# First attention of a two-layer transformer: the parts of q and k split by TensorE and ScalarE instead of VectorE, ScalarE and GpSimd

## The chip, the cores and the metric

The kernel runs on one core of a Trainium2 chip. The metric is the device time of one execution in microseconds, lower is better. A core has five engines with queues of their own: TensorE (PE in the profile) multiplies matrices, VectorE (DVE), ScalarE (ACT) and GpSimd (POOL) work element by element, and SyncE (SP) issues transfers here. They meet only through semaphores.

## What is computed

Two transformer layers over x of shape 2 x 512 x 256: softmax attention, a mixture of experts, linear attention, a second mixture of experts. The change lies in the first attention, with 16 heads of 16 dimensions:

```python
q = (x @ Wq.T + bq).reshape(B, S, NH, HD).transpose(0, 2, 1, 3)
k = (x @ Wk.T + bk).reshape(B, S, NH, HD).transpose(0, 2, 1, 3)
v = (x @ Wv.T + bv).reshape(B, S, NH, HD).transpose(0, 2, 1, 3)
scores = jnp.einsum('bhqd,bhkd->bhqk', q, k) / np.sqrt(HD).astype(jnp.float32)
probs = jax.nn.softmax(scores, axis=-1)
ctx = jnp.einsum('bhqk,bhkd->bhqd', probs, v)
```

where x is the normalised input, B = 2, S = 512. All is float32.

## The kernel before

**Three parts.** To keep nearly float32 accuracy with bf16 products, q and k are each written as a sum of three bf16 parts: the value rounded, what it leaves rounded, and what that leaves rounded. There are eight blocks i = 0..7 of 128 rows x 512 tokens (proj_key: q or k, batch b, half m of the heads). project(i) (L1371) makes block i in a PSUM bank by two float32 products, each of which the trace shows as two passes. ScalarE's first_part(i) (L749) adds the bias and rounds into PC (part 1). VectorE's remainder(i) (L989) writes RES = PSUM + bias - part 1 and frees the bank. ScalarE's second_part(i) (L759) rounds RES (part 2). GpSimd's third_part(i) (L614) writes RES - part 2 (part 3). PC holds four blocks, RES two, so remainder(i) waits for third_part(i-2), and first_part and third_part of i >= 4 wait for the moves of i-4.

**Moves.** SyncE copies the parts into the tiles QP and KP, where the six combinations of parts lie one below another in 96 partitions: six DMAs of 128 KB per block (move_part, L500). move_pair(i) (L507) issues the twelve of blocks i and i+1 in the order first parts of both, second and third of i, second and third of i+1. Pairs 0 and 2 are issued at the start, pair 4 behind the negated maxima of unit 0, pair 6 behind those of unit 1.

**The loop.** A unit u is four heads of one batch; eight units of four quarters each run as one loop over q (L1428). Quarter q holds: four products for the row maxima of unit q // 4 (maxima, L1425), reduced by VectorE from three banks in rotation (L1023); from quarter 7 on four score products (L1459) of the unit seven quarters behind, ScalarE's exponentials (L790), and one quarter later the product with v (L1478). Beside these, quarters 0 and 1 hold the v products of the second batch, quarters 2 to 5 hold project(4) to project(7), half of each after each two maxima, and quarters 3 to 6 the splitting of blocks 4 to 7. When a unit's maxima are complete VectorE negates and splits them in four small steps (NM, L1035 to L1038); TensorE transposes NM one quarter later into bank 7 (L1465), ScalarE copies that to NMT (L797), and three small DMAs (L540) put it in QP, where that unit's scores need it (wait on negmax_loaded, L1454). Bank 7 is also that of project(7), which therefore waits for the copy of NMT(0).

**SyncE's queue** is in program order: in quarter 4 NMT(0) and pair 4; in quarter 8 NMT(1) and pair 6; from quarter 10 on two pieces per quarter of the next stage's weights (L518) and of zeroed rows (L521), each quarter's pieces ahead of its NMT.

**GpSimd's queue** is also in program order: identity, constants, third parts of 0 to 3, two clears of rows of KP (L625, needed by the scores of quarter 7), index constants, third parts of 4 to 7, then the addition of the output bias to the rows of x (L669).

Of the kernel before, what the change touches and what calls it, by code (L numbers as in the profile page):

```python
# [24 lines left out]
P = 128  # L25
# [147 lines left out]
def plan():  # L173
# [5 lines left out]
    for kt in range(KT):  # L179
        u.add(("xt", 0, 1, kt))  # L180
    for pr in range(2):
        u.add(("v", 0, pr), 4 + pr)
    for q in range(NQ):
        w = quarter_of(q)
        if "max" in w:
# [76 lines left out]
def two_layers(nc, d):  # L262
    uses = plan()
    ctx = ExitStack()
    with ctx:
# [3 lines left out]
        def sem(name):  # L269
            return ctx.enter_context(nc.semaphore(name))  # L270
# [17 lines left out]
        def part(region, at, *shape, dt=F32):  # L288
            n = 1
            for s in shape:  # L290
                n *= s
            words = n // 2 if dt == BF16 else n
            v = region[:, at:at + words]
            if dt != F32:
                v = v.bitcast(dt)
            if len(shape) == 2:
                v = v.rearrange("p (a b) -> p a b", a=shape[0])
            elif len(shape) == 3:
                v = v.rearrange("p (a b c) -> p a b c", a=shape[0], b=shape[1])
            return v  # L300
# [10 lines left out]
        bv_row = part(R2, 7424, H)  # L311
        bo_row = part(R2, 7680, H)
        PC = part(R3, 0, 4, 3 * S, dt=BF16)
        RES = part(R3, 3072, 2, S)
        HS = part(R3, 0, MS, S)
        SSG = part(R3, 3072, 2, S)
        PD = part(R3, 0, 2, NH * P)
# [31 lines left out]

        identity = sb("identity", [P, P])  # L350
        identity_bf = sb("identity_bf", [P, P], BF16)
        ones_bf = sb("ones_bf", [P, P], BF16)
        before_bf = sb("before_bf", [P, P], BF16)
        diff = sb("diff", [P, P])
# [63 lines left out]
        xn_done = sem("xn_done")  # L418
        part1_done = sem("part1_done")
        part2_done = sem("part2_done")  # L420
        part3_done = sem("part3_done")
        parts_moved = sems("parts_moved", 8)
        bias_added = sem("bias_added")
        negmax_done = sem("negmax_done")
# [51 lines left out]
        def _(sp):  # L476
# [22 lines left out]

            def move_part(i, k):  # L500
                qk, b, m = proj_key(i)
                sp.wait_ge((part1_done, part2_done, part3_done)[k], i + 1)
                for g in groups[qk][k]:
                    sp.dma_start((QP, KP)[qk][b][HD * g:HD * g + HD, HP * m:HP * m + HP, :],  # L504
                                 PC[:, i % 4, S * k:S * k + S]).then_inc(parts_moved[i], 16)
# [88 lines left out]
        def _(pool):  # L594
# [11 lines left out]
                            pattern=[[-1, P]], channel_multiplier=1).then_inc(consts, 1)  # L606
            pool.wait_ge(consts, 1)
            g.tensor_copy(identity_bf[:], identity[:]).then_inc(consts, 1)
            link(g.memset(blank[:], 0.0))
            g.memset(blank[:, ROW - 1:ROW], 4.0 * B * S).then_inc(consts, 1)  # L610
            g.memset(eps[:], 1e-5).then_inc(consts, 1)
            g.memset(part(R2, 0, T * VS), 1.0).then_inc(consts, 1)

            def third_part(i):  # L614
                pool.wait_ge(part2_done, i + 1)
                if i >= 4:
                    pool.wait_ge(parts_moved[i - 4], 96)
                g.tensor_tensor(PC[:, i % 4, 2 * S:3 * S], RES[:, i % 2, :], PC[:, i % 4, S:2 * S],
                                ALU.subtract).then_inc(part3_done, 1)

            for i in range(4):
                third_part(i)
            pool.wait_ge(part3_done, 4)
            for b in range(B):
                g.memset(KP[b][KR:KR + 3, :, :].rearrange("p h t -> p (h t)").bitcast(F32), TWO_ONES)\  # L625
                    .then_inc(consts, 1)
# [32 lines left out]
            pool.wait_ge(in_small, 16 * 4)  # L659
            g.tensor_scalar(nslopes_row[:], slopes_row[:], -1.0, None, ALU.mult).then_inc(iotas, 1)  # L660
            g.tensor_scalar(nslopes_col[:], slopes_col[:], -1.0, None, ALU.mult).then_inc(iotas, 1)
            for i in range(4, 8):
                third_part(i)

            pool.wait_ge(in_rows0, 32)
            for b in range(B):
                pool.wait_ge(xn_done, TB * (b + 1))
# [53 lines left out]
        def _(act):  # L721
# [34 lines left out]
                s.activation(PC[:, i % 4, 0:S], ps[:, bank, :], ACT.Identity, bias=bias_col[:, qk, m:m + 1])\  # L756
                    .then_inc(part1_done, 1)

            def second_part(i):  # L759
                wait_drained(act, ("qk", i))  # L760
                s.activation(PC[:, i % 4, S:2 * S], RES[:, i % 2, :], ACT.Copy).then_inc(part2_done, 1)

            norm_sqrt(0, 0)
            take_xt(0, 0)
            norm_sqrt(0, 1)
            for i in range(4):
                first_part(i)
                if i:
                    second_part(i - 1)
            second_part(3)  # L770
            take_xt(0, 1)
            s.activation(unread[:], eps[:], ACT.Exp)
            for q in range(NQ):
                w = quarter_of(q)
                if "split" in w:
                    second_part(w["split"])
                if "project" in w:
                    first_part(w["project"])
                if "score" in w:
# [152 lines left out]
        def _(dve):  # L932
# [53 lines left out]
                for pr in range(2):  # L986
                    scale_rows(n, 1, pr)

            def remainder(i):  # L989

                qk, b, m = proj_key(i)
                dve.wait_ge(part1_done, i + 1)
                if i >= 2:
                    dve.wait_ge(part3_done, i - 1)
                bank, _ = uses.at["qk", i]
                v.scalar_tensor_tensor(RES[:, i % 2, :], ps[:, bank, :], bias_col[:, qk, m:m + 1],
                                       PC[:, i % 4, 0:S], ALU.add, ALU.subtract).then_inc(drained[bank], 1)

            def take_v(b, pr):
                bank = wait_filled(dve, ("v", b, pr))  # L1000
                if (b, pr) == (0, 0):
# [7 lines left out]

            for b in range(B):  # L1010
                normalise(0, b)
            dve.wait_ge(in_bias, 16)
            for i in range(4):
                remainder(i)
            for pr in range(2):
                take_v(0, pr)
            for q in range(NQ):
# [5 lines left out]
                        v.reduce_max(MX[:, u, h, qt:qt + 1], ps[:, bank, :], AX.X).then_inc(drained[bank], 1)  # L1023
                if "v" in w:
                    take_v(*w["v"])
                if "split" in w:
                    remainder(w["split"])
                if "max" in w and qt == 3:

                    mx = MX[:, u, :, :].rearrange("p h q -> p (h q)")  # L1030
# [310 lines left out]
        def _(pe):  # L1341
# [29 lines left out]
            def project(i, kts=range(KT)):  # L1371
# [9 lines left out]
                if kts[-1] == KT - 1:  # L1381
                    ins.then_inc(filled[bank], 1)

            def token_products(key, b, pr, src, w, es=range(2)):

                if es[0] == 0:
                    wait_free(pe, key)
                bank, _ = uses.at[key]
                for e in es:
                    t = TB * b + 2 * pr + e  # L1390
                    ins = product(ps[:, bank, H * e:H * e + H], [(src[:, kt, tok(t)], w[kt]) for kt in range(KT)])
                if es[-1] == 1:
                    ins.then_inc(filled[bank], 1)
# [10 lines left out]
            transposes(0, 0)  # L1404
            for kt in range(KT):
                wait_drained(pe, ("xt", 0, 0, kt))
            for i in range(4):
                project(i)
            transposes(0, 1)
            def project_v(b, pr, es=range(2)):  # L1410
                if pr == 0 and es[0] == 0:
                    pe.wait_ge(in_w[2], 16)
                    for kt in range(KT):
                        wait_drained(pe, ("xt", 0, b, kt))
                token_products(("v", b, pr), b, pr, XT, w0(2, slice(0, H)), es)

            for pr in range(2):
                project_v(0, pr)

            def maxima(u, qt, heads):  # L1420

# [6 lines left out]
            for q in range(NQ):  # L1428
                w = quarter_of(q)
                if "max" in w:  # L1430
                    u, qt = w["max"]
                    b, g = divmod(u, 4)
                    if qt == 0 and g % 2 == 0:
                        for i in (4 * b + g, 4 * b + g + 1):
                            pe.wait_ge(parts_moved[i], 96)
                    if "score" in w:
                        maxima(u, qt, (0,))
                    else:

                        for half in range(2):  # L1440
                            maxima(u, qt, (2 * half, 2 * half + 1))
                            if "v" in w:
                                project_v(*w["v"], (half,))
                            elif "project" in w:
                                project(w["project"], (half,))
                            elif q == LAG - 1:
                                keep_warm(("s", 0, 0, 0), 14)
# [384 lines left out]
```

## Time and profile before

| | us |
|---|---|
| timed runs, median of 3 (lowest, highest) | 486.91 (485.61, 487.85) |
| profiled execution | 484.76 |
| its span | 483.0 |
| TensorE busy | 435.9 (90%) |
| VectorE busy | 245.3 (51%) |
| ScalarE busy | 170.2 (35%) |
| GpSimd busy | 91.7 (19%) |

Times in the views count from the start of the span. A row of a timeline gives start, duration, engine, line of the kernel, operation, written tile <- read tiles, form, count, and in brackets how long the engine was idle ahead of it and what ended that. Names of tiles in the big regions R1 to R4 all show as R. The six DMAs of a block show as R<-R, the negated maxima as R<-NMT. SPq is SyncE's queue: its durations are those of issuing, not of the transfer. In windows the DMA share is the mean busy share of the 16 DMA engines (it can read a little over 1), and PEclk, the column ahead of it, is the granted clock of TensorE as a share of 2.4 GHz.

### The profile page before, as it was taken

Reading aid. Unit: us, or ns where it says so; the run is one execution under the profiler, and the core shown is the slowest. Engines: PE = TensorE matmul, PEld = TensorE weight load, DVE = VectorE, ACT = ScalarE, POOL = GpSimd, SP = SyncE. Lnnn points to the kernel's source line nnn. Section 1 sums busy time; section 2 is a strip of 40 time slices with the busy share of each in tenths; the row PEclk is TensorE's granted clock in tenths of the full one; section 3 lists DMA queues with packets and bytes.
Section 4 is the critical chain, followed back from the end, with each engine's and each line's share of the span. In section 5 each row is a group of like instructions: output and inputs, shape, how many; then the busy total and the mean of one; then the engine's idle time right before and its main releaser. Section 6 shows DMA issues by size and latency. Waiting matters only on the chain.

```text
span 483.0 us, 6782 instructions
## 1 busy us (share of the span) xinstructions
PE 435.9 (90%) x2287; PEld 252.0 (52%) x2287; DVE 245.3 (51%) x552; ACT 170.2 (35%) x351; POOL 91.7 (19%) x102
## 2 busy tenths in 40 slices
PE   6677599899899899799999998989989899999994
PEld 4442222233422374276777756565857656666663
DVE  5358978688494245413222207785685613333332
ACT  3502456577478832102343382323003021111110
POOL 2751500000000000750000037530000421111112
PEclk9979979899999998799999999999999999999998
DMA  6992989665370000535997123180000163221000
GB/s 198 118 117 27 111 98 246 231 224 174 134 263 3 2 0 1 174 112 164 325 322 264 56 88 99 44 355 4 1 1 1 73 229 97 68 58 43 12 17 0
DMA packets 33408, 55.01 MB, mean 114 GB/s; under 512 B 5469, under 2 KB 22111, under 8 KB 33248
## 3 DMA queue, kind: packets, MB, share of 16 engines
q1 hardware_dynamic: 30480, 47.23, 36.7%
q0 software_dynamic: 2896, 7.36, 4.5%
q8 instruction: 20, 0.33, 0.3%
q14 instruction: 12, 0.10, 0.1%
HBM read 32.55 MB, written 16.54 MB: 102 GB/s over the span
## 4 chain that ended last, share of the span: by engine, by line
PE 74%; DVE 13%; issue 4%; DMA 4%; ACT 3%; SPq 1%; POOLq 0%; POOL 0%; DVEq 0%; ACTq 0%
PE ps L1364 49%; PE ps L1478 5%; DVE MX L1023 5%; PE ps L1459 4%; PE ps L1425 4%; PE ps L1580 2%; DMA R<-NMT 2%; PE ps L1550 2%; PE ps L1674 2%; DMA R<-R 1%; PE ps L1697 1%; PE ps L1350 1%; SPq L504 1%; PE ps L1486 1%; PE ps L1693 1%
## 5 line engine op out<-in xcount | busy, mean ns | idle before, releaser
L1364 PE MATMUL ps<-R 128*128 (+1 forms) x520 | 155.9, 444 | 2.2 <-DVE R L1229 1.8
L1364 PEld LDWEIGHTS ps<-R 128*128 128x128 f32 x520 | 94.0, 190 | 37.9 <-issue 26.4
L1023 DVE TENSOR_REDUCE MX<-ps 128x1 f32<-128x512 f32 x128 | 79.9, 683 | 21.8 <-PE ps L1425 21.8
L790 ACT ACTIVATE R<-ps 128x512 f32<-128x512 f32 x128 | 67.3, 604 | 33.1 <-PE ps L1459 32.9
L1182 DVE TENSOR_TENSOR R<-ps,R 128x176 f32<-128x176 f32 (+1 forms) x38 | 18.2, 480 | 90.0 <-PE ps L1364 49.7
L1425 PE MATMUL ps<-R 96*128 96x512 bf16 x128 | 49.8, 403 | 14.0 <-issue 7.1
L681 POOL DMA_INDIRECT sorted_x<-rows_all,slot x24 | 24.1, 1002 | 178.1 <-DVE slot L1145 171.4
L1459 PE MATMUL ps<-R 99*128 99x512 bf16 x128 | 47.2, 394 | 3.6 <-DMA R<-NMT 2.9
L1364 PE MATMUL ps<-XT,R 128*128 128x512 f32 x88 | 43.6, 652 | 3.2 <-DVE R L1229 3.2
L860 ACT ACTIVATE R<-ps 128x176 f32<-128x176 f32 (+1 forms) x38 | 16.3, 428 | 65.2 <-PE ps L1364 65.2
L1425 PEld LDWEIGHTS ps<-R 96*128 96x128 bf16 x128 | 12.7, 100 | 50.2 <-issue 24.9
L1478 PE MATMUL ps<-R 128*32 128x512 f32 x256 | 35.3, 624 | 0.6 <-ACT R L790 0.6
L1364 PEld LDWEIGHTS ps<-XT,R 128*128 128x128 f32 x88 | 18.1, 209 | 25.1 <-issue 21.0
L690 POOL DMA_INDIRECT R<-sorted_y,slot x16 | 15.4, 962 | 75.9 <-DMA sorted_y<-R 71.3
L714 POOL DMA_INDIRECT out<-R,target x15 | 14.8, 985 | 72.8 <-DVE R L1197 67.0
L848 ACT ACTIVATE R<-ps 128x256 f32<-128x256 f32 x38 | 14.4, 381 | 32.1 <-PE ps L1550 19.0
L1364 PE MATMUL ps<-W,XT 128*128 128x256 f32 x96 | 24.2, 400 | 0.9 <-DVE rows_all L949 0.9
L1283 DVE TENSOR_TENSOR R<-ps,R 128x2048 f32<-128x2048 f32 x8 | 18.3, 2288 | 7.9 <-PE ps L1674 7.9
L1364 PEld LDWEIGHTS ps<-W,XT 128*128 128x128 f32 x96 | 19.0, 202 | 5.9 <-issue 2.1
L1459 PEld LDWEIGHTS ps<-R 99*128 99x128 bf16 x128 | 12.4, 100 | 18.5 <-issue 5.6
L1187 DVE COPY R<-ps 128x256 f32<-128x256 f32 (+1 forms) x38 | 19.9, 524 | 0.4 <-PE ps L1580 0.4
L1229 DVE TENSOR_TENSOR R<-ps,R 128x512 f32<-128x512 f32 (+1 forms) x12 | 8.0, 688 | 20.8 <-ACT R L840 11.3
(195 smaller groups left out, 471.9 us busy)
## 6 DMA issues: line engine op xcount, KB each, us to landing
R<-in_ffn SPq DMA_DIRECT2D x16, 512.0 KB, 5.0
R<-in_ffn SPq DMA_DIRECT2D x20, 352.0 KB, 5.3
R<-R SPq DMA_DIRECT2D x48, 128.0 KB, 6.9
sorted_x<-blank SPq DMA_DIRECT2D x8, 514.0 KB, 4.0
R<-in_gate SPq DMA_DIRECT2D x1, 4096.0 KB, 14.9
R<-sorted_x SPq DMA_DIRECT2D x15, 257.0 KB, 2.9
sorted_x<-blank SPq DMA_DIRECT2D x12, 256.0 KB, 2.5
R<-sorted_x SPq DMA_DIRECT2D x23, 128.0 KB, 3.5
```

The costliest lines, as they stand in the source:

```text
L681: g.indirect_dma_start(sorted_x[n], bass.IndirectOffsetOnAxis(ap=slot[:, k, t:t + 1], axis=0), rows_all[:, t, 0:(H, ROW)[n]], None).then_i ...
L690: g.indirect_dma_start(bufs0[6][:, i, :], None, sorted_y, bass.IndirectOffsetOnAxis(ap=slot[:, k, t:t + 1], axis=0))\
L790: s.activation(PT[:, i % NPT, :], ps[:, bank, :], ACT.Exp, scale=1.0 / HD ** 0.5)\
L860: ins = s.activation(sg[:, j % 2, :], ps[:, bank, 0:hw], ACT.Silu)
L1023: v.reduce_max(MX[:, u, h, qt:qt + 1], ps[:, bank, :], AX.X).then_inc(drained[bank], 1)
L1182: v.tensor_tensor(hh[:, j % 2, 0:hw], up, sg[:, j % 2, 0:hw], ALU.mult).then_inc(drained[bank], 1)
L1187: v.tensor_copy(ht[:, j % 2, 0:w], ps[:, bank, 0:w]).then_inc(drained[bank], 1)
L1283: v.tensor_tensor(PD[:, n % 2, :], ps[:, 0:SCORE_BANKS, :].rearrange("p k i -> p (k i)"), DT.rearrange("p h i -> p (h i)"), ALU.mult).then ...
L1364: ins = t_.matmul(out, lhsT, rhs, start=n == 0, stop=n == len(pairs) - 1, **kw)
L1425: t_.matmul(ps[:, bank, :], QP[b][0:KR, 4 * g + h, tok(qt)], KP[b][0:KR, 4 * g + h, :], start=True, stop=True).then_inc(filled[bank], 1)
L1459: t_.matmul(ps[:, bank, :], KP[b][0:KR + 3, 4 * g + h, tok(kt)], QP[b][0:KR + 3, 4 * g + h, :], start=True, stop=True).then_inc(filled[ban ...
L1478: ins = t_.matmul(ps[32 * h:32 * h + 32, 6, :], VA[:, TB * b + kt, col:col + 32], PT[:, (16 * u + 4 * kt + h) % NPT, :], start=kt == 0, st ...
```

## The change

The remainder and its successor are made inside the PSUM bank: TensorE adds to it the product of minus the identity (bf16) with the part just made, so ScalarE can round the next part straight from the bank, with the same bias. RES, remainder, second_part and third_part go. A bank is freed by ScalarE's reading of the third part; SyncE and GpSimd wait for that. In the loop, take_off(i, 0) comes after the first two maxima of its quarter and take_off(i, 1) after the other two, each ahead of half a projection. At the start the projections 0 and 1 come first, and the subtractions are laid between later work by hand; v(0, 0) and v(0, 1) move from banks 4 and 5 to banks 0 and 1.

```diff
     for pr in range(2):
-        u.add(("v", 0, pr), 4 + pr)
+        u.add(("v", 0, pr), pr)
...
-                sp.wait_ge((part1_done, part2_done, part3_done)[k], i + 1)
+                if k < 2:
+                    sp.wait_ge((part1_done, part2_done)[k], i + 1)
+                else:
+                    wait_drained(sp, ("qk", i))
...
             g.tensor_copy(identity_bf[:], identity[:]).then_inc(consts, 1)
+            g.tensor_scalar(minus_bf[:], identity[:], -1.0, None, ALU.mult).then_inc(minus_made, 1)
...
-            for i in range(4):
-                third_part(i)
-            pool.wait_ge(part3_done, 4)
+            wait_drained(pool, ("qk", 3))
+            pool.wait_ge(consts, 5)
...
-            for i in range(4, 8):
-                third_part(i)
-
             pool.wait_ge(in_rows0, 32)
...
-            def second_part(i):
-                wait_drained(act, ("qk", i))
-                s.activation(PC[:, i % 4, S:2 * S], RES[:, i % 2, :], ACT.Copy).then_inc(part2_done, 1)
+            def next_part(i, k):
+
+                qk, b, m = proj_key(i)
+                act.wait_ge(taken_off[k - 1], i + 1)
+                bank, _ = uses.at["qk", i]
+                ins = s.activation(PC[:, i % 4, S * k:S * k + S], ps[:, bank, :], ACT.Identity,
+                                   bias=bias_col[:, qk, m:m + 1])
+                if k == 1:
+                    ins.then_inc(part2_done, 1)
+                else:
+                    ins.then_inc(drained[bank], 1)
...
-            for i in range(4):
-                first_part(i)
-                if i:
-                    second_part(i - 1)
-            second_part(3)
+            first_part(0)
+            first_part(1)
+            for k in (1, 2):
+                for i in range(2):
+                    next_part(i, k)
+            first_part(2)
+            first_part(3)
+            for k in (1, 2):
+                for i in range(2, 4):
+                    next_part(i, k)
             take_xt(0, 1)
...
                 if "split" in w:
-                    second_part(w["split"])
+                    for k in (1, 2):
+                        next_part(w["split"], k)
...
-            dve.wait_ge(in_bias, 16)
-            for i in range(4):
-                remainder(i)
...
-                if "split" in w:
-                    remainder(w["split"])
...
+            def take_off(i, k):
+
+                bank, _ = uses.at["qk", i]
+                pe.wait_ge((part1_done, part2_done)[k], i + 1)
+                t_.matmul(ps[:, bank, :], minus_bf[:], PC[:, i % 4, S * k:S * k + S], start=False, stop=True,
+                          skip_group_check=True).then_inc(taken_off[k], 1)
...
-            for i in range(4):
-                project(i)
+            project(0)
+            project(1)
+            pe.wait_ge(minus_made, 1)
+            take_off(0, 0)
+            project(2, (0,))
+            take_off(1, 0)
+            project(2, (1,))
+            take_off(0, 1)
+            take_off(1, 1)
+            project(3)
             transposes(0, 1)
+            take_off(2, 0)
+            take_off(3, 0)
...
-            for pr in range(2):
-                project_v(0, pr)
+            project_v(0, 0)
+            take_off(2, 1)
+            take_off(3, 1)
+            project_v(0, 1)
...
                             maxima(u, qt, (2 * half, 2 * half + 1))
+                            if "split" in w:
+                                take_off(w["split"], half)
```

## Rows read from the trace of the kernel before

**Rows 1.** timeline of TensorE: start, us, engine, line, operation, tiles, form, count [idle before <-releaser]

```profile
27.50 1.01 PE L1425 MATMUL ps<-R 96*128 96x512 bf16 x2 [7.05 <-issue]
...
37.10 1.02 PE L1380 MATMUL ps<-XT,W 128*128 128x512 f32 x2
...
37.97 0.60 PE L1425 MATMUL ps<-R 96*128 96x512 bf16 x2
...
46.97 1.10 PE L1380 MATMUL ps<-XT,W 128*128 128x512 f32 x2 [1.98 <-ACT NMT L797]
...
60.58 0.61 PE L1425 MATMUL ps<-R 96*128 96x512 bf16 x1 [4.21 <-DVE MX L1023]
...
67.73 0.39 PE L1425 MATMUL ps<-R 96*128 96x512 bf16 x1
...
70.58 0.39 PE L1425 MATMUL ps<-R 96*128 96x512 bf16 x1
...
86.47 0.42 PE L1459 MATMUL ps<-R 99*128 99x512 bf16 x1 [2.95 <-DMA R<-NMT]
...
90.72 0.39 PE L1425 MATMUL ps<-R 96*128 96x512 bf16 x1
```

**Rows 2.** windows: stretch, busy us by engine, granted clock, DMA share, GB/s

```profile
25.20:32.00 6.80, 4.50 (x11) 3.08 (x12) 2.58 (x4) 0.00 (x0) 5.68 (x20) 0.51 1.15 114
...
59.40:66.10 6.70, 5.52 (x17) 1.33 (x18) 4.33 (x10) 1.88 (x4) 0.07 (x1) 0.50 0.60 73
...
86.70:90.00 3.30, 3.30 (x11) 0.94 (x13) 2.25 (x5) 2.30 (x4) 0.00 (x0) 0.50 0.38 145
```

**Rows 3.** page, chain that ended last, by line

```profile
PE ps L1364 49%; PE ps L1478 5%; DVE MX L1023 5%; PE ps L1459 4%; PE ps L1425 4%; PE ps L1580 2%; DMA R<-NMT 2%; PE ps L1550 2%; PE ps L1674 2%; DMA R<-R 1%; PE ps L1697 1%; PE ps L1350 1%; SPq L504 1%; PE ps L1486 1%; PE ps L1693 1%
```

**Rows 4.** timeline of SyncE: start, us, line, what it issues, count

```profile
11.78 15.59 SPq L504 DMA_DIRECT2D R<-R  x24
...
48.79 7.74 SPq L504 DMA_DIRECT2D R<-R  x12
...
62.43 1.81 SPq L540 DMA_DIRECT2D R<-NMT  x3
64.29 7.71 SPq L504 DMA_DIRECT2D R<-R  x12
```

**Rows 5.** windows with the DMA share as the last number but one

```profile
41.00:50.00 9.00, 6.22 (x25) 2.42 (x24) 7.20 (x16) 2.57 (x5) 2.30 (x2) 1.00 0.01 2
62.40:66.00 3.60, 3.60 (x14) 0.88 (x7) 1.39 (x3) 1.03 (x3) 0.00 (x0) 0.50 0.15 33
66.00:86.40 20.40, 17.34 (x97) 5.08 (x95) 15.63 (x29) 12.44 (x25) 0.52 (x1) 0.99 1.08 222
```

**Rows 6.** view of line L504: moves issued at 48.79, then at 55.92

```profile
DMA to landing us min/median/max: 3.3/3.3/3.3
...
DMA to landing us min/median/max: 8.1/8.1/8.1
```

**Rows 7.** timeline of ScalarE

```profile
38.16 0.69 ACT L756 ACTIVATE R<-ps,bias_col 128x512 bf16<-128x512 f32 x1 [17.28 <-PE ps L1380]
```

**Rows 8.** timeline of VectorE

```profile
41.58 0.17 DVE L1035 TENSOR_SCALAR NM<-MX 128x16 bf16<-128x16 f32 x1
...
44.68 0.74 DVE L996 SCALAR_TENSOR_TENSOR R<-ps,bias_col,R 128x512 f32<-128x512 f32 x1
...
53.23 2.48 DVE L1023 TENSOR_REDUCE MX<-ps 128x1 f32<-128x512 f32 x4
55.74 1.63 DVE L1035 TENSOR_SCALAR NM<-MX 128x16 bf16<-128x16 f32 x1
57.41 2.10 DVE L1036 SCALAR_TENSOR_TENSOR nres<-MX,NM 128x16 f32<-128x16 f32 x1
```

**Rows 9.** timeline of GpSimd

```profile
29.41 0.56 POOL L652 TENSOR_SCALAR diff<-diff 128x128 f32<-128x128 f32 x1
...
55.17 4.30 POOL L669 TENSOR_TENSOR rows_all<-rows_all,R 128x1024 f32<-128x1024 f32 x2
```

More of the change, by code:

```diff
@@ L313, in two_layers @@
         PC = part(R3, 0, 4, 3 * S, dt=BF16)
-        RES = part(R3, 3072, 2, S)
         HS = part(R3, 0, MS, S)
@@ L351, in two_layers @@
         identity_bf = sb("identity_bf", [P, P], BF16)
+        minus_bf = sb("minus_bf", [P, P], BF16)
         ones_bf = sb("ones_bf", [P, P], BF16)
@@ L420, in two_layers @@
         part2_done = sem("part2_done")
-        part3_done = sem("part3_done")
+        minus_made = sem("minus_made")
+        taken_off = sems("taken_off", 2)
         parts_moved = sems("parts_moved", 8)
@@ L612, in _ @@
             g.memset(part(R2, 0, T * VS), 1.0).then_inc(consts, 1)
[L614 to L619, printed above, removed]
-            for i in range(4):
-                third_part(i)
-            pool.wait_ge(part3_done, 4)
+            wait_drained(pool, ("qk", 3))
+            pool.wait_ge(consts, 5)
             for b in range(B):
@@ L987, in normalise_pairs @@
                     scale_rows(n, 1, pr)
[L989 to L997, printed above, removed]
             def take_v(b, pr):
```

## Prediction

> **What bounds the kernel now.** The change lies in the first attention, so I read the first 90 us. The timeline of TensorE comes first and tells where it paused and for what [rows 1]. The first products of q and k (L1425) start at 27.50. At 46.97 project(7) had waited 1.98 us for the copy of NMT, which frees bank 7. At 60.58 a pause of 4.21 us ends; it waited for VectorE. At 86.47 a pause of 2.95 us ends; it waited for the landing of the third block of negated maxima, NMT(2). After the long pauses the granted clock was at its lower level, 1.2 GHz, from 25.2 to 32.0, 59.4 to 66.1 and 86.7 to 90.0 [rows 2]. In the page's chain by line the landings of NMT have 2% of the span, some 9 us, and TensorE's f32 products (L1364), all of the later stages, 49% [rows 3].
>
> The SyncE timeline [rows 4] and the DMA shares [rows 5] explain why that small DMA takes so long. The order of issue is fixed by the code: NMT(0), the moves of the parts of 4 and 5, NMT(1), those of 6 and 7, two weight pieces for each of quarters 10 to 12, NMT(2). A dozen moves takes 7.7 us to issue, and longer to transfer: the first of the dozen of 48.79 landed after 3.3 us, at 52.1, its last, issued at 55.92, after 8.1, at 64.0 [rows 6], a step of (64.0 - 52.1) / 11 = 1.08 us. The DMA engines lie idle from 41 to 50 and nearly so from 62.4 to 66; from 66 to 86.4 they are full without a break. So the landing of NMT(2), 86.43, is the start of the last dozen plus 20 us of transfers, and the compute engines change it only by letting that dozen start sooner. It is issued from 64.29, behind NMT(1), whose copy ends just before 62.43.
>
> **First projections (9 to 27.5 us).** First parts 0 and 1 are made by the same work as before, and SyncE issues its first move at 11.78 either way. Then TensorE gets eight subtractions. Such a product (128 rows of bf16, 512 columns) stands nowhere in the trace. Below it is bounded by L1425, 0.39 us recorded for one and 0.60 for two, so started every 0.22 or less; above by one pass of the f32 projections, two of which are recorded as 1.02, some 0.43 apart once the same tail is taken off [rows 1]. I take 0.22, the row of equal type and width: 8 x 0.22 = 1.8 us, at most 3.4. ScalarE makes a part from PSUM in 0.69 us (L756) [rows 7]; it now makes all three. By hand, with these: the second part of 0 is ready at 14.0, its third at 15.8, and the third of 1 at 16.4; TensorE does project(3), transposes, subtractions of 2 and 3, and the v products until 22.3 (before 20.45, where its pause began). SyncE comes to the third part of 0 at 17.0 and of 1 at 19.0, and all parts of 2 and 3 (last at 22) are asked for after 23. SyncE's 24 issues end 15.59 us after 11.78, while 24 moves of 1.08 take 26: the queue is always behind, so this stage costs and gains nothing, and 27.50 stays. If the cover were gone, each us of lateness would move all that follows. The products v(0, .) are kept in banks 0 and 1; their takers end by 23.5, before bank 0 is wanted. The extra GpSimd operation for minus the identity takes 0.56 us by the nearest operation of its kind and size (L652) [rows 9]; it sits before eps, which ScalarE needs only once VectorE has the moments. I take 0, hidden by the load of x and the moments; uncovered it would cost its 0.56. GpSimd's two clears of KP wait for the last part of 3 and start near 22, when the last part is made, and are needed at 52, as quarter 7 begins.
>
> **Quarters 3 to 6 (38 to 52 us), where i = 4 to 7 are split.** VectorE loses four remainders of 0.74 us (L996) that stand on the chain [rows 8], and the stall of 1.98 us, since ScalarE's copy of NMT(0) no longer queues behind a remainder. In their place comes a round trip. From the end of a projection: 0.04 to ScalarE (38.12 to 38.16) [rows 1, 7], 0.69 for the first part, and back by an estimate of 0.10 (46.82 to 46.97 below is 0.15), with only 0.44 of two maxima to cover it. Per quarter TensorE then needs 0.2 (tail of the last product) + 0.04 + 0.69 + 0.10, then 0.22 subtraction, 0.86 half a projection (two passes), 0.44 two maxima, 0.22 and 0.86 again: 3.6 us; VectorE needs only 2.5 for four maxima, so TensorE with ScalarE becomes the bound here. Quarter 3 starts at 37.97, quarter 4 ends at 45.2, first part 6 at 46.1 and the copy of NMT(0) at 46.3. Before it ended at 46.82: the dozen of 48.79 less 1.86 for three NMT issues, as from 62.43 to 64.29, and 0.1 for the hand-off [rows 4]. That is **0.5 us earlier**. Quarter 7 starts near 52.3, and its four maxima are reduced by 55.0 against 55.7. This part itself is almost an exchange of one bound for another.
>
> **GpSimd's bias addition (L669).** In program order it followed the third parts of 4 to 7, so it ran from 55.17 for 4.30 us [rows 9], and in that time two small VectorE operations between SBUF tiles took 1.63 and 2.10 us instead of 0.17 [rows 8]. That is the pause before 60.58. Without third parts it runs right behind the constants, 33.5 to 37.8, when VectorE reduces maxima from PSUM. The four reduces of 53.23 to 55.71 kept to 2.48 us, 0.62 each, though GpSimd began its addition under the last of them [rows 8, 9], so I cost the overlap at 0; the other bound, a reduce held for all of it, is 4.3. NM(1) is then ready at 55.8 against 59.9, and TensorE ends quarter 8 at 58.1. Before, its maximum of that quarter waited until 60.58 and the clock was low behind it; quarter 10 began at 67.73. With 2.85 a quarter it now begins at 61.0, 6.7 us earlier.
> The Trainium skill (SBUF — State Buffer, Who interferes with whom) has the pair of ports shared by VectorE and GpSimd as an exclusive lock that concerns fast-mode operations and those with two SBUF inputs, and never a reduce on this chip. By that rule the overlap costs 0, the 4.3 us falls away and the sum is the same. The trace agrees where it can: 1.63 and 2.10 against an unchanged 2.48.
>
> **What is late next.** NMT(1) is copied at 57.8 instead of 62.4, so SyncE has issued it and begins on the parts of 6 and 7 at 59.7, while the previous dozen still moves. That dozen starts 0.5 us earlier and ends at 63.5. The next follows without the hole: its last move lands at 63.5 + 0.2 + 12 x 1.08 = 76.7. Before, it was 64.29 + 3.3 + 11 x 1.08 = 79.5. The six pieces and NMT(2) add the same 6.9 us: 83.6 against 86.43. **This gate gives 2.9 us** (0.5 + 2.4). TensorE is there at about 77 instead of 83.5 and waits over 6 us: more than half of its lead is lost. After it the chain is made of TensorE's products, which take no time from the first attention, and with 2% for NMT in all there is no room for a second such gate [rows 3]: what follows moves along.
>
> **The clock.** It was low for 4.5, 5.5 and 3.5 us after work resumed [rows 1, 2]. With a pause of 6 instead of 3 us at the last gate I expect some 5 us. The stretch from 86.47 to 90.72 took 4.25 instead of 2.85 us with 3.3 us low, which is 0.4 lost per us: 0.5 us, bounds 0 and 1.4. The low stretch after 60 goes, but its gain is inside the waiting. Before 27.5 the pause falls from 7.05 to 5.2 us; I keep the low stretch there, and if it did not come, quarter 0 would be 2 us faster and the gate with it.
> Sum: 2.9 - 0.5 = 2.4 us. The profiled execution of 484.76 becomes 482.4. It lies 2.15 under the median of the timed runs, 486.91, from which the same saving gives **484.5 us**.
>
> **Rivals.**
> A, the forecast: gate at about 83.6, 484.5, own range 483.2 to 485.7. For it: the full DMA share from 66 to 86.4. Chance 0.50.
> B, more: the queue itself moves earlier, since the clock holds after the shorter pause before 27.5; 2 us more, 482.3. Against: it fell after pauses of 4.2 and 3 us. Chance 0.19.
> C, nothing measurable: hand-offs cost 0.2 us more each (two per quarter, NMT(0) 0.8 later, so the gate gives 2.1) and the clock takes 1.4: 486.2. Chance 0.19.
> D, slower: GpSimd's addition at 33.5 to 37.8 holds the reduces up after all. Then NMT(0) is 4.3 - 0.5 = 3.8 us late, the hole saves 2.4, the clock costs 0.5, and the sum is 1.9 us slower, 488.8. It decides from 2.4 us of blocking on. By the port rule of the Trainium skill (same page and section) it would not occur. Chance 0.09.
> E, the change does not do what it says: VectorE's chain is relieved, but the products wait on the accumulating bank, each 0.43 instead of 0.22 apart; 4 more of 0.21 before NMT(0) and the saving is 1.6, 485.3. Chance 0.03.
>
> **Chances.** A difference of 0.5%, 2.4 us, is about what a measurement of this kernel can tell from none. The forecast stands on that bound, so half of A counts as faster, with B: 0.25 + 0.19 + 0.01 = 0.45. Same: 0.25 + 0.19 + 0.02 + 0.02 of D = 0.48. Slower: 0.07. The range goes from B's outer part, 481.5, to the near part of D, 487.3.
>
> **What would show it.** Right: L1425 first starts at 27.5; the loop's quarters 3.6 us; L669 at 33 to 38 and NM operations of 0.17; DMA share full from 50 to about 83; a pause of 6 us on NMT before a product near 83.6. Wrong: reduces over 0.8 us beside L669 (D), a first maximum after 28, NMT(0) issued after 48, or a gate that TensorE passes before 82.

## Result and profile after

The changed kernel took 479.61 us in the median (479.38 to 481.74) beside a kernel before of 487.38 (483.68 to 488.51): ratio 0.9889, interval 0.985 to 0.9928. Timed again with more rounds it took 479.78 beside 483.86, ratio 0.9914, interval 0.988 to 0.9949. By the two ratios it is faster by 5.4 and 4.2 us, where 2.4 was forecast (the two medians of the first comparison lie 7.8 us apart, more than its interval allows, so the second is the one to go by). Taken off the 486.91 that the prediction started from, the ratios give 481.5 and 482.7: better than the 483.2 to 485.7 that it called its own, and at the lower edge of and inside its whole range of 481.5 to 487.3. The profiled execution's span is 477.6 against 483.0.

The timeline of TensorE in the changed kernel, with the rows that answer to [rows 1] (columns as there; L1437 are the maxima products, L1473 the score products, L1381 the subtractions):

```profile
27.32 1.01 PE L1437 MATMUL ps<-R 96*128 96x512 bf16 x2 [5.19 <-issue]
...
39.46 1.02 PE L1373 MATMUL ps<-XT,W 128*128 128x512 f32 x2 [0.57 <-ACT R L750]
40.31 0.60 PE L1437 MATMUL ps<-R 96*128 96x512 bf16 x2
40.75 0.38 PE L1381 MATMUL ps<-R,minus_bf 128*128 128x512 bf16 x1
40.97 1.02 PE L1373 MATMUL ps<-XT,W 128*128 128x512 f32 x2
41.83 0.60 PE L1437 MATMUL ps<-R 96*128 96x512 bf16 x2
42.77 0.39 PE L1381 MATMUL ps<-R,minus_bf 128*128 128x512 bf16 x1 [0.35 <-ACT R L750]
...
56.77 0.39 PE L1437 MATMUL ps<-R 96*128 96x512 bf16 x1 [0.83 <-DVE MX L1018]
...
77.16 0.39 PE L1437 MATMUL ps<-R 96*128 96x512 bf16 x1
82.68 0.61 PE L1473 MATMUL ps<-R 99*128 99x512 bf16 x1 [5.13 <-DMA R<-NMT]
...
87.64 0.60 PE L1437 MATMUL ps<-R 96*128 96x512 bf16 x1
```

The start has not moved. The pause of 4.21 us on VectorE is 0.83. The pause on NMT(2) has grown from 2.95 to 5.13 us and ends 3.8 us earlier, at 82.68 instead of 86.47. SyncE's timeline, for [rows 4], and the windows, for [rows 2, 5] (granted clock, DMA share and GB/s last):

```profile
11.74 15.63 SPq L508 DMA_DIRECT2D R<-R  x24
46.49 1.84 SPq L544 DMA_DIRECT2D R<-NMT  x3
48.38 7.75 SPq L508 DMA_DIRECT2D R<-R  x12
58.20 1.81 SPq L544 DMA_DIRECT2D R<-NMT  x3
60.05 8.02 SPq L508 DMA_DIRECT2D R<-R  x12
```

```profile
26.70:33.40 6.70, 6.08 (x15) 3.86 (x16) 3.34 (x6) 0.00 (x0) 6.19 (x21) 0.50 1.15 117
...
62.40:66.00 3.60, 3.17 (x18) 0.95 (x17) 2.90 (x6) 2.22 (x6) 0.00 (x0) 1.00 1.16 120
66.00:82.60 16.60, 11.45 (x66) 3.33 (x63) 10.86 (x22) 8.42 (x18) 0.52 (x1) 0.96 1.09 236
81.30:88.10 6.80, 5.42 (x17) 1.28 (x18) 2.78 (x7) 2.71 (x5) 0.00 (x0) 0.50 0.71 257
```

The stretch 62.4 to 66 had a DMA share of 0.15 [rows 5]; now it is full. The low clock after 59.4 is gone, that before 32 and that at the last gate are still there, the latter for 5.4 us after work resumed. VectorE and GpSimd, for [rows 8, 9]:

```profile
33.24 2.70 DVE L1018 TENSOR_REDUCE MX<-ps 128x1 f32<-128x512 f32 x4
...
36.46 3.67 DVE L1018 TENSOR_REDUCE MX<-ps 128x1 f32<-128x512 f32 x6
...
55.31 0.17 DVE L1028 TENSOR_SCALAR NM<-MX 128x16 bf16<-128x16 f32 x1
55.52 0.17 DVE L1029 SCALAR_TENSOR_TENSOR nres<-MX,NM 128x16 f32<-128x16 f32 x1
```

```profile
33.10 4.31 POOL L663 TENSOR_TENSOR rows_all<-rows_all,R 128x1024 f32<-128x1024 f32 x2
```

The addition has moved to 33.1 to 37.4. The reduces of the two rows above, six of which began beside it, took 0.68 to 0.69 us each and in a row start every 0.60, as in the kernel before. The steps of NM(1) are 0.17.

**Where the 5.4 us between the two profiles lie.** I cut each trace at three products: the first maxima product (A), the first score product of unit 2 (B), the first maxima product of quarter 16 (C).

| | A | B | A to B | B to C | C to end |
|---|---|---|---|---|---|
| before | 27.50 | 86.47 | 58.97 | 4.25 | 392.3 |
| after | 27.32 | 82.68 | 55.36 | 4.96 | 390.0 |
| difference | 0.2 | | 3.6 | -0.7 | 2.3 |

So 3.1 us (0.2 + 3.6 - 0.7) lie up to C in the first attention, and 2.3 us lie behind it, where the change touches nothing.

### The profile page after: what moved, and what is told of

The parts are those of the page before. It is cut to its first block, busy times and chain, and to the rows that moved or that the text cites. A ratio compares the mean times of both kernels' runs of the same rounds, so it can differ in the third digit from the quotient of the medians.

```text
span 477.6 us, 6796 instructions
## 1 busy us (share of the span) xinstructions
PE 437.3 (92%) x2301; PEld 254.5 (53%) x2303; DVE 236.8 (50%) x544; ACT 176.2 (37%) x359; POOL 83.2 (17%) x95
## 3 DMA queue, kind: packets, MB, share of 16 engines
q1 hardware_dynamic: 30480, 47.23, 37.4%
## 4 chain that ended last, share of the span: by engine, by line
PE 73%; DVE 8%; DMA 6%; issue 4%; ACT 3%; SPq 2%; POOL 2%; POOLq 0%; DVEq 0%; ACTq 0%
PE ps L1357 46%; PE ps L1492 5%; PE ps L1437 4%; PE ps L1473 3%; DMA R<-NMT 3%; DVE MX L1018 3%; PE ps L1594 2%; PE ps L1373 2%; PE ps L1564 2%; PE ps L1688 2%; POOL sorted_x L675 2%; DMA R<-R 1%; PE ps L1711 1%; PE ps L1343 1%; SPq L508 1%
## 5 line engine op out<-in xcount | busy, mean ns | idle before, releaser
L1018 DVE TENSOR_REDUCE MX<-ps 128x1 f32<-128x512 f32 x128 | 80.2, 683 | 22.3 <-PE ps L1437 22.0
L798 ACT ACTIVATE R<-ps 128x512 f32<-128x512 f32 x128 | 67.1, 605 | 31.3 <-PE ps L1473 31.0
L1437 PE MATMUL ps<-R 96*128 96x512 bf16 x128 | 49.1, 401 | 7.0 <-issue 5.2
L1473 PE MATMUL ps<-R 99*128 99x512 bf16 x128 | 46.4, 388 | 6.0 <-DMA R<-NMT 5.6
L1357 PE MATMUL ps<-XT,R 128*128 128x512 f32 x88 | 39.1, 596 | 2.9 <-DVE R L1222 2.9
L1437 PEld LDWEIGHTS ps<-R 96*128 96x128 bf16 x128 | 12.6, 100 | 42.3 <-issue 24.0
L1357 PEld LDWEIGHTS ps<-XT,R 128*128 128x128 f32 x88 | 16.4, 190 | 22.0 <-issue 18.2
L684 POOL DMA_INDIRECT R<-sorted_y,slot x16 | 15.5, 972 | 72.2 <-DMA sorted_y<-R 67.7
L1473 PEld LDWEIGHTS ps<-R 99*128 99x128 bf16 x128 | 12.3, 99 | 20.2 <-DMA R<-NMT 6.1
L1594 PE MATMUL ps<-identity,R 128*128 128x128 f32 x106 | 17.8, 273 | 0.0
```

The source lines that it names most:

```text
L798: s.activation(PT[:, i % NPT, :], ps[:, bank, :], ACT.Exp, scale=1.0 / HD ** 0.5)\
L1357: ins = t_.matmul(out, lhsT, rhs, start=n == 0, stop=n == len(pairs) - 1, **kw)
L1437: t_.matmul(ps[:, bank, :], QP[b][0:KR, 4 * g + h, tok(qt)], KP[b][0:KR, 4 * g + h, :], start=True, stop=True).then_inc(filled[bank], 1)
L1473: t_.matmul(ps[:, bank, :], KP[b][0:KR + 3, 4 * g + h, tok(kt)], QP[b][0:KR + 3, 4 * g + h, :], start=True, stop=True).then_inc(filled[ban ...
L1594: ins = t_.transpose(ps[:, bank, tok(k)], hh[:, j % 2, c:c + P], identity[:])
```

## Experiments

All stretches are from profiles of this kind; the times are ratios to the kernel before on the same chip. keep_warm(key, n), which some edits use, puts n small bf16 products on TensorE whose results nobody reads.

**GpSimd's place alone.**

```diff
--- the kernel before
+            [the addition of bo_row to x]
             for i in range(4, 8):
                 third_part(i)
-            [the addition of bo_row to x]
```

> The kernel before with one edit: GpSimd's addition of the output bias to x stands ahead of the third parts of blocks 4 to 7 instead of behind them. No subtraction on TensorE. Theory 1 (what the change gives runs through GpSimd's place and the transfer queue): the addition runs at about 31.5 to 35.8 us, the small VectorE steps of NM(1) take 0.17 instead of 1.63 and 2.10, NMT(1) is issued near 59 instead of 62.4, the hole in the transfers before the last dozen moves closes, and scores of unit 2 start near 84.2 instead of 86.47: about 2.2 us faster than before. Theory 2 (the gain is that of VectorE's and GpSimd's work moved to TensorE and ScalarE): the gate stays within 0.5 us of 86.4 and the time within 0.5 us of before.

Measured: A to B 56.60 (29.89 to 86.49), 2.4 us less than before, ratio 0.9954 (0.9923 to 0.9985). A lies at 29.89 because the 16 passes of the first projections took 9.49 instead of 7.10 us in this execution (more on this in the last section). Counted from A all is as theory 1 had it, with the steps at 0.17 and the gate still waiting:

```profile
58.28 0.17 DVE L1034 TENSOR_SCALAR NM<-MX 128x16 bf16<-128x16 f32 x1
58.49 0.18 DVE L1035 SCALAR_TENSOR_TENSOR nres<-MX,NM 128x16 f32<-128x16 f32 x1
```

```profile
59.74 0.39 PE L1424 MATMUL ps<-R 96*128 96x512 bf16 x1 [0.83 <-DVE MX L1022]
...
86.49 0.61 PE L1458 MATMUL ps<-R 99*128 99x512 bf16 x1 [5.58 <-DMA R<-NMT]
```

NMT(1) is issued 31.3 us behind A (61.16) instead of 34.9 (62.43), and the addition runs at 34.28. Two thirds of the gain up to B come from one statement's place in GpSimd's program, with no subtraction on TensorE; theory 2 fell.

**The changed kernel with GpSimd's addition put back beside NM(1).**

```diff
--- the changed kernel
+            wait_filled(pool, ("mx", 2, 0, 0))
             pool.wait_ge(in_rows0, 32)
```

> The changed kernel with one wait added: GpSimd's addition of the output bias waits for the first maxima product of quarter 8, so it falls again beside NM(1), about 54.7 to 59.0 us. Theory 1: NM(1) is held for some 3.5 us, NMT(1) is issued near 61.5 instead of 58.2, part of the hole in the transfers returns and the scores of unit 2 start at 84.5 to 86 instead of 82.68: 2 to 3 us slower than the changed kernel. Theory 2: the start stays near 82.7 and the time within 0.5 us of the changed kernel.

Measured: A to B 58.20 (29.59 to 87.79), 2.8 us more than after, ratio 0.9953 (0.992 to 0.9986). VectorE's small steps are held as in the kernel before (1.63 and 2.10 there):

```profile
57.24 1.58 DVE L1029 TENSOR_SCALAR NM<-MX 128x16 bf16<-128x16 f32 x1
58.86 2.09 DVE L1030 SCALAR_TENSOR_TENSOR nres<-MX,NM 128x16 f32<-128x16 f32 x1
60.98 0.17 DVE L1031 CAST NM<-nres 128x16 bf16<-128x16 f32 x1
```

```profile
56.62 4.30 POOL L664 TENSOR_TENSOR rows_all<-rows_all,R 128x1024 f32<-128x1024 f32 x2 [20.69 <-PE ps L1438]
```

The two experiments agree: of 3.6 us, 2.4 to 2.8 are GpSimd's place, and 0.8 (58.97 to 58.20) to 1.2 (56.60 to 55.36) the moved subtractions and roundings. Up to C the picture is a little different, as the clock takes its part at the gate: from A to C it is 63.2 us in the kernel before, 61.6 with GpSimd early, 63.1 in the changed kernel with GpSimd late, and 60.3 in the changed kernel. The last but one gained nothing up to C and is still 2.3 us faster in time, clear of noise (0.992 to 0.9986); that part must lie elsewhere, and the section on both kernels again takes it up.

The Trainium skill (SBUF — State Buffer, Who interferes with whom) states that a VectorE instruction with two SBUF inputs, or a tensor_scalar in a two-port mode, contends with a GpSimd instruction, that the one issued first blocks the other for its whole length, and that a reduce on this chip never contends. The trace agrees: the two halves of the addition end at 58.79 and 60.92, the two held steps at 58.82 and 60.95, while the reduces beside the addition in the changed kernel kept their 0.68.

**SyncE's order: NMT ahead of the same quarter's pieces.** One edit, made in both kernels:

```diff
-                if "max" in w and q >= BULK:
-                    [issue this quarter's pieces]
                 if "negmax" in w:
                     [issue NMT]
+                if "max" in w and q >= BULK:
+                    [issue this quarter's pieces]
```

> The kernel before with one edit: in SyncE's program each quarter's weight pieces stand behind that quarter's NMT instead of ahead of it, so four pieces instead of six are queued ahead of NMT(2). Theory 1 (the landing of NMT(2) waits for the transfers ahead of it in the same queue): it lands near 84.6 instead of 86.43, the scores of unit 2 start there, 1.8 us faster, and 0.5 us either way for the clock behind the shorter pause. Rival: NMT lands when its own issue and latency let it, so nothing moves.

Measured on the kernel before: A to B 56.18 (29.05 to 85.23), 2.8 us less, pause 0.79, and B to C falls from 4.25 to 2.63, with no low clock behind B. Ratio 0.9931 (0.9902 to 0.9961). The rival fell. The landing of NMT(2) still comes last here, as the pause shows, but 2.8 us sooner where 1.8 was expected. From the landing of the last move to that of NMT(2) it is 4.25 us instead of 6.89, so 2.6 of the 2.8 lie in that stretch. Pieces land 0.9 us apart; why two fewer gave more than 1.8 was not tried.

> The changed kernel with the same edit of SyncE's order. Theory 1: TensorE's lead at the gate is 6.2 us over the kernel before and the queue lets through only 3.8 of it; with two pieces fewer ahead of NMT(2) the scores of unit 2 start near 80.9 instead of 82.68, 1.8 us faster than the changed kernel. Rival: no change in time.

Measured on the changed kernel: A to B 52.90 (29.73 to 82.63), 2.5 us less than after, still with a pause of 2.99 and the low clock behind it; ratio 0.987 (0.9829 to 0.9911). Of this 1.8 us were expected for two pieces fewer, and from the last move's landing to that of NMT(2) it is 4.37 instead of 6.06, 1.7 less. The other 0.8 lie ahead of that: the last move landed 48.5 us behind A (78.22) instead of 49.3 (76.58). Why is open; it landed 49.0 behind A in the second profile of the changed kernel, unedited.

**No pieces ahead of NMT(2).** The same order with BULK, the quarter from which pieces are issued, at 12 instead of 10, in both kernels:

> The changed kernel with NMT ahead of each quarter's weight pieces in SyncE's order and the pieces beginning at quarter 12 instead of 10, so none lies ahead of NMT(2). Theory 1: NMT(2) lands right behind the last dozen moves, within 0.5 us of TensorE's arrival; from the first maxima product to the first score product of unit 2 it takes 50 to 51 us instead of 55.4, and with the clock kept the kernel is 6 to 7 us faster than the changed one, 474 to 476 us beside a kernel before of 484. Rival: the pause moves to NMT(3) or to the weights of the next stage and less than half of that arrives.

> The changed kernel with NMT first and the pieces from quarter 12 on, timed a second time, on the same chip as the kernel before with the same edit. Expected: the stretch to the scores of unit 2 again 50.2 us, ratio to the kernel before 0.976 to 0.982.

> The kernel before with the queue cleared as in the changed kernel's best variant: NMT ahead of each quarter's weight pieces and the pieces from quarter 12 on. Theory 1 (the queue, not the engines, keeps back most of TensorE's lead in the changed kernel): here TensorE arrives last, at 83.5, so the stretch from the first maxima product to the first score product of unit 2 is 56 us and 50.2 in the changed kernel with the same edit; the change is then worth 5 to 6 us, not 3 to 4, and this kernel takes 479 to 481 us beside one of 484. Rival: the change is worth the same 3 to 4 us with the queue cleared, so this stretch is 54 us or less.

| | A | B | A to B | B to C | ratio |
|---|---|---|---|---|---|
| changed, queue cleared | 27.46 | 77.70 | 50.24 | 2.63 | 0.9781 (0.9735 to 0.9827) |
| changed, queue cleared, again | 29.07 | 78.87 | 49.80 | 2.63 | 0.9791 (0.9751 to 0.9832) |
| before, queue cleared | 29.04 | 84.19 | 55.15 | 2.62 | 0.9894 (0.9859 to 0.9929) |

The timeline of TensorE at B, the changed kernel (again) and then the kernel before, both with the queue cleared:

```profile
78.48 0.39 PE L1437 MATMUL ps<-R 96*128 96x512 bf16 x1
78.87 0.39 PE L1473 MATMUL ps<-R 99*128 99x512 bf16 x1
79.10 0.38 PE L1437 MATMUL ps<-R 96*128 96x512 bf16 x1
```

```profile
61.64 0.61 PE L1425 MATMUL ps<-R 96*128 96x512 bf16 x1 [4.21 <-DVE MX L1023]
...
83.97 0.39 PE L1425 MATMUL ps<-R 96*128 96x512 bf16 x1
84.19 0.38 PE L1459 MATMUL ps<-R 99*128 99x512 bf16 x1
```

Neither pauses for NMT(2), as expected. With the queue in the way the change was worth 3.6 - 0.7 us from A to C; with the queue cleared in both it is worth 5.1 (55.15 less the mean of 50.24 and 49.80, and nothing for the clock), and on the same chip 479.92 against 473.33. So the queue did hold back nearly half of the change's worth, and the rival of before_nmt_clear, a worth of 3 to 4 us, fell. The changed kernel with the queue cleared is also the best version found, 474.44 and 473.33 us. Beside the change alone on the same chip, 479.78, that is 5.3 us less; 6 to 7 were expected. From A to C it is 7.5 and 7.9 us less in the profiles (52.9 and 52.4 for 60.3), so up to C more than the expected came. Behind C they took 392.6 and 389.5 us, the two of the change alone 390.0 and 388.0 (below).

**The price of the clock at the gate.**

```diff
+                    if u == 2 and kt == 0:
+                        keep_warm(("s", 2, 0, 0), 90)
                     if kt == 0:
                         pe.wait_ge(negmax_loaded[u], 48)
```

> The changed kernel with 90 small products (some 5 us, results unused) ahead of TensorE's wait for NMT(2), so the pause is filled. If the lower clock behind the pause costs what I read, the stretch from the first score product of unit 2 to the first maxima product of the next quarter is 2.9 us instead of 4.96 and the kernel is 1.5 to 2.5 us faster than the changed one; if something else (the reduces, the exponentials) sets that stretch, it stays near 5.

Measured: B to C 2.63 instead of 4.96, as in the row of products that follows without a gap, so the clock alone made that difference of 2.3 us.

```profile
79.40 5.19 PE L1399 MATMUL ps<-identity_bf 128*128 128x128 bf16 x90
84.53 0.39 PE L1475 MATMUL ps<-R 99*128 99x512 bf16 x1
...
87.15 0.39 PE L1437 MATMUL ps<-R 96*128 96x512 bf16 x1
```

But the time did not follow: 0.9929 (0.9899 to 0.996) beside 0.9914 (0.988 to 0.9949) for the changed kernel, where 1.5 to 2.5 us less were expected. The profile shows where they went in one execution. From A to C it is 57.4 us instead of 60.3, but A lies at 29.74 instead of 27.32, as the first projections ran at the slow pace, and from C to the end it is 389.9 as in the changed kernel (390.0), with the clock low for 3.4 us at 191 here and for 6.8 at 364.6 there. Whether either is more than chance in the timed executions is open, so a gain in time from filling the gate is not shown.

**TensorE's start, padded.**

```diff
             take_off(3, 0)
+            keep_warm(("mx", 0, 0, 2), 32)
```

> The changed kernel with 32 small products (1.8 us at full clock, results unused) more in TensorE's start, behind the first subtractions of blocks 2 and 3: the cost that I estimated for all eight subtractions there, a second time. Theory 1: the first maxima product waits for transfers; it stays 15.6 us behind SyncE's first issue and the time stays within 0.5 us of the changed kernel. Rival: TensorE's start is on the path, and all that follows is 1.8 us later.

Measured: A is not 15.6 but 16.8 us behind the first move (11.81 to 28.62), ratio 0.993 (0.9901 to 0.996). Both theories miss. TensorE was idle for 4.57 us ahead of A, so its work was not on the path; the last of the twelve moves landed 9.5 us after its issue instead of 8.3. Profiled once more:

> The changed kernel with 32 small products more in TensorE's start, a second look. The first look had the first maxima product 16.8 us behind the first move instead of 15.6, because the last of the twelve moves landed 1.2 us later, not because TensorE was busy. If that was one execution's transfer, it is 15.6 again; if the padding delays SyncE's queue, 16.8 again.

Measured: 17.0 (13.43 to 30.42), so it is no single execution's. The DMA view of the padded kernel, 20 to 28 us, shows one transfer more than that of the changed one, a fetch of instructions (queue, packets, MB, share):

```profile
q1 hardware_dynamic: 1061, 0.97, 113.7%
q8 instruction: 1, 0.02, 1.4%
```

In the changed kernel, as in the one before, this fetch falls at 36 to 40 us, behind the moves of the first pair:

```profile
q8 instruction: 1, 0.02, 2.7%
```

With 64 more instructions on TensorE it falls earlier, and a share of 1.4% of 16 engines over 8 us is 1.8 us on one of them. The landings fit: the first nine of the twelve moves land as in the changed kernel (the ninth 12.2 us behind the first issue), the fetch begins at 21.99, 10.2 behind it, and the last three land 13.7, 14.9 and 16.7 behind it instead of 13.3, 14.3 and 15.5. SyncE issued the twelfth at the same time as without padding (7.2 behind the first), so it is not SyncE's queue that was delayed. In the other twelve profiles the fetch falls behind the moves of the first pair, at 36.7 to 39.5, and A is 15.5 to 15.8 behind the first move. The coincidence was seen twice; that the fetch is the cause was not tried by itself.

**Both kernels again, for the part behind the first attention.**

> The changed kernel, unedited, timed again beside the kernel before in more rounds. Theory 1 (the change saves 3.6 us up to the scores of unit 2 and gives back 0.7 to the clock behind the longer pause; what else the first comparison showed, another 2.5 us behind the first 100 us, comes from stretches of lower clock in later stages that fall differently in each execution): ratio 0.991 to 0.995, and in this profile the stretch from the first maxima product to the first score product of unit 2 is again 55.4 us, against 59.0 before. Rival (the change shifts the later stages into a better place every time): ratio 0.989 again, and again no low stretch between 150 and 210 us.

> The kernel before, unedited, for a second profile. From the first maxima product to the first score product of unit 2 it should again take 59.0 us (within 0.5), with a pause near 3 us at its end. If the stretches of lower clock behind the first attention fall by chance, the time from the first maxima product of quarter 16 to the end is anywhere between 388 and 393 us; if they belong to this kernel, it is 392 again.

| | A to B | B to C | C to end | low clock between C and the last 15 us |
|---|---|---|---|---|
| before | 58.97 | 4.25 | 392.3 | 182.3 to 185.7, 195.9 to 202.8 |
| before, again | 58.91 | 4.24 | 392.4 | 182.2 to 185.6, 195.9 to 202.7 |
| after | 55.36 | 4.96 | 390.0 | 364.6 to 371.4 |
| after, again | 55.13 | 4.97 | 388.0 | none |

The windows of the kernel before, the kernel before again, the changed kernel again and the one with the gate filled (granted clock third from the end):

```profile
182.30:185.70 3.40, 3.40 (x6) 1.32 (x5) 2.71 (x13) 2.62 (x5) 0.00 (x0) 0.50 0.02 5
...
195.90:202.70 6.80, 5.57 (x7) 2.47 (x8) 2.82 (x6) 1.79 (x3) 4.97 (x7) 0.50 0.77 252
```

```profile
182.30:185.50 3.20, 3.20 (x5) 1.25 (x4) 2.61 (x12) 2.54 (x5) 0.00 (x0) 0.50 0.02 5
196.00:202.60 6.60, 5.54 (x7) 2.45 (x8) 2.69 (x5) 1.79 (x3) 4.89 (x6) 0.50 0.79 259
```

```profile
172.00:182.00 10.00, 9.75 (x42) 5.80 (x42) 4.23 (x21) 5.16 (x9) 0.00 (x0) 1.00 0.01 2
182.00:186.00 4.00, 4.00 (x19) 1.84 (x18) 2.08 (x11) 0.23 (x1) 0.00 (x0) 1.00 0.00 0
191.00:199.00 8.00, 6.58 (x16) 3.00 (x17) 4.30 (x9) 2.38 (x4) 6.17 (x7) 1.00 0.73 238
```

```profile
191.30:194.60 3.30, 2.94 (x4) 1.40 (x5) 2.19 (x4) 1.19 (x2) 2.65 (x3) 0.50 0.77 287
```

A to B repeats to 0.2 us, B to C to 0.01. The ratio of the changed kernel, 0.9914, lies just inside the 0.991 to 0.995 of theory 1, but the low stretches between 150 and 210 us stayed away a second time, as the rival had it, and in the kernel before they came a second time. So the two theories are not decided by these.

The instructions from C on are the same in both kernels. Lined up one by one, TensorE's instructions in the first two profiles are 2.9 us apart at C, 4.6 behind the first low stretch of before, 7.6 behind the second, and 5.4 behind the stretch of after at 364 to 371. The same work with the queue cleared in the changed kernel took 392.6 once (low at 172 and 186) and 389.5 the other time (low at 172 only). So the 2.3 us behind C come from the clock in each execution.

All fourteen profiles, those of the experiments with them, say more than four. From C to the end the three without a low stretch took 388.0 to 388.2 us, the five with one 389.1 to 390.8, and the six with two 390.9 to 393.3. The two of before, 3.4 and 6.8 us long near 180 and 195, appear in four of the five profiles with the old splitting and, at 172 and 186, in one of the nine with the new one. The means are 392.3 and 389.6. With the changed kernel that has GpSimd late and gained nothing up to C, this makes it likely that the change also shifts how often the clock falls there, and that 1 to 3 us of its time come from that (4.2 less 3.1 by the timing, 2.7 by the means). What decides it stays open: no run tried it by itself.

## Why the prediction was right and where it was short

- **What bounds the kernel:** right. NMT(2) behind the transfers of its queue is the gate. Taking pieces away from ahead of it moved B in both kernels.
- **First stage, cost 0:** right. A at 27.32 for 27.5, TensorE's start work done at 22.1 for 22.3, A 15.6 us behind SyncE's first move, 15.7 in the kernel before. Its cover has one hole that I had not seen: with more instructions there an instruction fetch fell among the moves, and they ended later.
- **Subtraction 0.22 us:** right, 0.38 recorded and 0.59 for two, so rival E fell.
- **Quarters of 3.6 us:** right; the subtractions that wait for ScalarE start at 42.77, 46.30 and 49.94. The copy of NMT(0) ended at 46.41 for 46.3, not 0.8 later, so rival C fell.
- **GpSimd's addition beside reduces, 0:** right, so rival D fell.
- **NMT(1) copied by 58.17 for 57.8, the last dozen moved by 76.6 for 76.7:** right.
- **"The six pieces and NMT(2) add the same 6.9 us":** the term that was mis-sized. From the last move's landing at 76.58 to that of NMT(2) at 82.64 it is 6.1, so the gate gave 3.8 instead of 2.9. With GpSimd's place alone it was 6.1 too, from 80.34 to 86.44. The prediction had carried over the 6.9 of the kernel before. There the six pieces ended 6.0 us behind the last move and the third NMT 0.9 behind them, beside a piece of the next quarter; in the changed kernel it was 5.5 and 0.6. That the pieces were issued later against the queue's end in the kernel before (from 72.04, with the last move landing at 79.5) may be the reason; it was not tried.
- **Clock, 0.5:** it took 0.7, within its bounds; 5.4 us low for some 5. The price per us was read too low: B to C takes 2.63 at full clock, not 2.85, so the 3.3 low us of the kernel before cost 1.6 and not 1.4.
- Together 3.1 us instead of 2.4 up to C. In the two profiles the rest of the 5.4 is the clock in later stages, for which the prediction had no term: it took one profile of before, with two low stretches behind 180, as the state of every execution. For the timed 4.2 the same is likely, and not shown. So the mechanism up to C came as forecast, and the time came out better for a reason that the prediction did not have.
- Rival B's 482.3 (its own sum gives 482.5) lies near the second timing, but not by its mechanism: the clock was low from 26.7 to 33.5, about as long as before. That the number fits is luck.
- **"More than half of its lead is lost":** missed. TensorE was ready at 77.55 (82.68 less 5.13) instead of 83.52, 6.0 us sooner, and started 3.8 sooner. Less than 40% was lost. The pause before B was 5.13 for a forecast of over 6.

## What to carry to other kernels

When work is taken off an engine, look at what stood behind it in that engine's program: here two thirds or more of the gain up to the gate came from a GpSimd addition that ran 22 us sooner and no longer blocked two 0.17 us steps of VectorE. Then follow the lead to the next small transfer that shares a queue with bulk ones: it let only 3.8 of 6.0 us through, and clearing the queue ahead of it was worth as much on the kernel before (ratio 0.9894) as the change itself. Compare traces by stretches between the same instructions; behind C the same work took 388.0 us in one profile of the changed kernel and 390.0 in another, and A lay at 27.3 there and at 29.7 in variants of it whose start was the same.

## What the hardware showed unexpectedly

- A pause of TensorE of 2.95 us was followed by 3.4 us at 1.2 GHz, and one of 5.13 us by 5.4 us; B to C took 2.63 at full clock, 4.25 and 4.96. The length of the pause alone does not set it: behind one of 2.99 us (the changed kernel with NMT first) the clock was low for 6.8 us, 82.6 to 89.4, and B to C took 4.96.
- A fetch of instructions of 0.02 MB takes 1.8 us of one DMA engine. When it fell among the moves of the first pair, they ended 1.2 to 1.4 us later, in two executions.
- The sixteen passes of the first projections took 7.1 us in some executions, 8.7 in another and 9.5 in a third, which shifts all that follows by 1.5 or 2.4 us. In before_nmt_first the granted clock was 0.50 from 8.9 to 12.3 and the passes there 0.85 us apart instead of 0.43. In before_bias_early they were 0.85 apart until 14 too, so the pace is that of the lower clock, yet the windows show 1.00: the profile's first record of the clock comes only at 14.3 there, and the 1.00 ahead of it is not a reading.
